# Start-up work moved into the static job lists, and 24 expert tiles instead of 16 placed in them

### What does this kernel compute?

```python
x = L0_attn_x
mod = (_silu(L0_c) @ L0_wmod).reshape(L0_c.shape[0], 6, 1, -1)
sa, ca, ga, sb, cb, gb = (mod[:, 0], ..., mod[:, 5])
ga = (2 * (ga >= 0) - 1) * jnp.maximum(jnp.abs(ga), 0.25)     # gb likewise
h = _layernorm(x, axis=-1) * (1 + ca) + sa
x = x + ga * _L0_attn_ref(h, wq, wk, wv)
h = _layernorm(x, axis=-1) * (1 + cb) + sb
x = x + gb * _L0_ffn_ref(h, w_gate, w_up, w_down)    # blockwise FP4 of activations and of weights
mod = (_silu(L1_c) @ L1_wmod)...                     # the same for layer 1
h = _layernorm(x, axis=-1) * (1 + ca) + sa
x = x + ga * _L1_attn_ref(h, ...)                    # shaped attention, 16 heads
h = _layernorm(x, axis=-1) * (1 + cb) + sb
x = x + gb * _L1_ffn_ref(h, ...)                     # attention, then 8 experts, the top 2 for each token
```

### Which lines change?

The prologue's pieces become jobs of an eighth lane, `start_jobs`. The load of the first `x` is issued first of all, then what the modulation needs, then the other weights. The fills of the token lists become a job after the first loads. The matmuls of the modulation run in three pieces, each when its weights are there. The quantisation of each weight matrix is cut into three DVE jobs, which write their temporaries into another buffer, and its transposes into two PE jobs. The modulation's arithmetic is done for four gates at once. `EARLY` goes from 16 to 24, so 47 tiles are left for the loop, and the scheduler's lane weights and switch prices have new values.

```diff
-EARLY = 16
+EARLY = 24
...
+def start_jobs():
+
+    jobs = [job("act", "cs", cost=0.3, kind="silu", after=[("wmod_in", 0)])]
+    for k in range(3):
+        jobs.append(job("pe", "modp", k, cost=4.0, after=[("cs",), ("wmod_in", k)], kind="f32", banks="pair"))
+        jobs.append(job("dve", "mod_out", k, cost=1.3, after=[("modp", k)], frees=("modp", k)))
+    jobs.append(job("dve", "mods", cost=7.0, after=[("mod_out", 2)]))
+    jobs.append(job("sp", "mod_store", cost=0.4, lag=2.2, after=[("mods",)]))
+    jobs.append(job("sp", "modc_in", 0, cost=0.4, lag=2.5, after=[("mod_store",), ("x_in", 0)]))
+    jobs.append(job("sp", "fills", cost=6.0, lag=14.0, after=[("modc_in", 0)]))
+    for m in range(3):
+        for k in range(3):
+            jobs.append(job("dve", "wquant", m, k, cost=(9.5, 4.9, 4.8)[k] * (1, 1, 0.72)[m],
+                            after=[("raw_in", m), ("mod_store",)]))
+        for c in range(2):
+            jobs.append(job("pe", "wturn", m, c, cost=1.3 if m < 2 else 1.6 - 0.8 * c, after=[("wquant", m, 2)], kind="f32", banks="pair"))
+            jobs.append(job("act", "wturn_out", m, c, cost=1.0 if m < 2 else 1.2 - 0.6 * c, after=[("wturn", m, c)], frees=("wturn", m, c)))
...
-    jobs = [job("sp", "x_in", n, cost=0.8, lag=6.0, after=[("sums_out", n - 1, 3), ("alpha", n - 1, 3)] * (n > 0) + [("base_out", n - 3)] * (n > 2)
+    jobs = [job("sp", "x_in", n, cost=3.7, lag=3.0 if n else 2.2, after=[("mod_store",)] * (n == 0) + [("sums_out", n - 1, 3), ("alpha", n - 1, 3)] * (n > 0) + [("base_out", n - 3)] * (n > 2)
...
-WEIGHTS = (0.8, 0.573, 1.261, 0.933, 1.25, 0.977, 0.586)
-TURN = {"pe": 13.0, "act": 3.0}
+WEIGHTS = (0.8, 0.602, 1.576, 0.933, 1.25, 1.075, 0.446, 0.754)
+TURN = {"pe": 10.0, "act": 10.0}
...
+INPUTS = {("x0_in",): 6.0, ("wmod_in", 0): 10.0, ("wmod_in", 1): 13.0, ("wmod_in", 2): 16.0, ("weights_in",): 34.0,
+          ("raw_in", 0): 22.0, ("raw_in", 1): 25.0, ("raw_in", 2): 28.0}
...
         def _(sp):
+            sp.dma_start(x[0][:], A["x"][0].rearrange("(t p) d -> p t d", p=P)).then_inc(s_x, 16)
...
-            sp.wait_ge(s_modw, 1)
-            sp.dma_start(mod_d, mod_rows[0:B].rearrange("b m d -> b (m d)")).then_inc(s_mods, 16)
-            sp.wait_ge(s_mods, 16)
-            sp.wait_ge(s_wc, 3)
+            def mod_store():
+                sp.wait_ge(s_modw, 1)
+                sp.dma_start(mod_d, mod_rows[0:B].rearrange("b m d -> b (m d)")).then_inc(s_mods, 16)
...
-            for m in range(3):
-                dve.wait_ge(s_wld[m], 16)
+            def wquant(m, k):
...
-                raw, tmp, c = blocks(raw_bufs[m]), blocks(qT_flat), blocks(kT_flat)
+                raw, tmp, c = blocks(raw_bufs[m]), blocks(quant_t), blocks(quant_c)
+                if k == 0:
+                    if m == 0:
+                        dve.wait_ge(s_mods, 16)
+                    dve.wait_ge(s_wld[m], 16)
```

More of the change, by code:

```diff
@@ L93, in turned_jobs @@
     return jobs
+def start_jobs():
[14 more added lines that the diff above has]
+            jobs.append(job("act", "wturn_out", m, c, cost=1.0 if m < 2 else 1.2 - 0.6 * c, after=[("wturn", m, c)], frees=("wturn", m, c)))
+    jobs.append(job("pe", "bturn", cost=0.2, after=[("weights_in",)], kind="f32", banks="side"))
+    jobs.append(job("dve", "bturn_out", cost=0.3, after=[("bturn",)], frees=("bturn",)))
+    return jobs
 def attention0_jobs(n):
-    jobs = [job("sp", "x_in", n, cost=0.8, lag=6.0, after=[("sums_out", n - 1, 3), ("alpha", n - 1, 3)] * (n > 0) + [("base_out", n - 3)] * (n > 2)
+    jobs = [job("sp", "x_in", n, cost=3.7, lag=3.0 if n else 2.2, after=[("mod_store",)] * (n == 0) + [("sums_out", n - 1, 3), ("alpha", n - 1, 3)] * (n > 0) + [("base_out", n - 3)] * (n > 2)
                 + [("values", 2 * GROUPS * (n - 2) + GROUPS - 1)] * (n > 1))]
     for half in range(2):
-        jobs.append(job("dve", "stats1", n, half, cost=1.5 + 0.7 * half, after=[("x_in", n)]))
+        jobs.append(job("dve", "stats1", n, half, cost=1.5 + 0.7 * half, after=[("x_in", n) if n else ("x0_in",)]))
     jobs.append(job("pool", "root_l", n, 0, cost=2.9, after=[("stats1", n, 1)]))
@@ L105, in attention0_jobs @@
                         + [("sums_add", n - 1, 3), ("split_c", 2 * n - 2, 7)] * (n > 0)))
-    jobs += turned_jobs("turn1", n, lambda half: [("ln1", n, half)] + [("qk1", n - 1, 7)] * (n > 0), 0.8)
+    jobs += turned_jobs("turn1", n, lambda half: [("ln1", n, half), ("x_in", n)] + [("qk1", n - 1, 7)] * (n > 0), 0.8)
     for u in range(8):
-        jobs.append(job("pe", "qk0", n, u, cost=1.72, after=[("turn1_out", n, 2 * (u % 2) + 1)], kind="f32", banks="side"))
+        jobs.append(job("pe", "qk0", n, u, cost=1.72, after=[("weights_in",), ("turn1_out", n, 2 * (u % 2) + 1)], kind="f32", banks="side"))
         jobs.append(job("act", "qk0_out", n, u, cost=0.62, after=[("qk0", n, u)], frees=("qk0", n, u)))
@@ L137, in rounding_jobs @@
         if i % 2:
-            jobs.append(job("dve", "round_a", n, i // 2, cost=3.6, after=[("ln2", n, i)]))
+            jobs.append(job("dve", "round_a", n, i // 2, cost=3.6, after=[("ln2", n, i)] + [("wquant", 2, 2)] * (n == 0)))
             jobs.append(job("dve", "round_c", n, i // 2, cost=3.1, after=[("round_a", n, i // 2)]))
@@ L150, in ffn_jobs @@
         if t < TT:
-            jobs.append(job("pe", "ffn_gate", n, t, cost=2.38, after=[("turn2_out", n, 3)], kind="f32", banks="pair"))
+            jobs.append(job("pe", "ffn_gate", n, t, cost=2.38, after=[("turn2_out", n, 3)] + [("wturn_out", 0, 1), ("bturn",)] * (n == 0 and t == 0), kind="f32", banks="pair"))
             jobs.append(job("act", "silu", n, t, cost=0.8, kind="silu", after=[("ffn_gate", n, t)] + [("hidden_a", n, t - 2)] * (t > 1),
                             frees=("ffn_gate", n, t)))
-            jobs.append(job("pe", "ffn_up", n, t, cost=2.38, after=[("turn2_out", n, 3)], kind="f32", banks="pair"))
+            jobs.append(job("pe", "ffn_up", n, t, cost=2.38, after=[("turn2_out", n, 3)] + [("wturn_out", 1, 1)] * (n == 0 and t == 0), kind="f32", banks="pair"))
             jobs.append(job("dve", "hidden_a", n, t, cost=4.0, after=[("silu", n, t), ("ffn_up", n, t)]
@@ L164, in ffn_jobs @@
                                 + [("down", n, t - 2)] * (t > 1), frees=("turn_h", n, t, k)))
-            jobs.append(job("pe", "down", n, t, cost=2.6, after=[("turn_h_out", n, t, 1)], kind="f32", banks="side"))
+            jobs.append(job("pe", "down", n, t, cost=2.6, after=[("turn_h_out", n, t, 1)] + [("wturn_out", 2, 1)] * (n == 0 and t == 0), kind="f32", banks="side"))
             jobs.append(job("dve", "ffn_out", n, t, cost=1.6 + 0.7 * (t == TT - 1), after=[("down", n, t)], frees=("down", n, t)))
@@ L428, in __init__ @@
         self.at = [{eng: 0 for eng in ENGINES} for _ in lanes]
-        self.end, self.free_at = {("modc_in", 0): 0.0}, {eng: 0.0 for eng in ENGINES}
+        self.end, self.free_at = dict(INPUTS), {eng: 0.0 for eng in ENGINES}
         self.start = {}
@@ L559, in lanes_of @@
     lanes.append(tile_jobs())
+    lanes.append(start_jobs())
     return lanes
@@ L778, in build @@
         BR = NE * HC
-        braw = hT[0:BR, 0, 0:P]
+        braw = ks[0][:].rearrange("p a g t -> p (a g t)").bitcast(F32)[0:BR, 0:P]
+        er_flat = er[:].rearrange("p a n -> p (a n)")
+        quant_t, quant_c = er_flat[:, 0:WG * D], er_flat[:, WG * D:2 * WG * D]
         mod_rows = er[:].rearrange("p a n -> p (a n)")[:, 0:(2 * MODS + 2) * D].rearrange("p (m d) -> p m d", d=D)
@@ L793, in build @@
         s_wq = sem("ffn_weight_quantised")
-        s_wt = sem("ffn_weight_turned")
-        s_wc = sem("ffn_weight_copied")
+        s_ct = sem("c_in")
+        s_wm = [sem(f"wmod{k}_in") for k in range(3)]
         s_cs = sem("silu_c_made")
-        s_modp = sem("mod_summed")
         s_modw = sem("mod_rows_made")
@@ L913, in _ @@
         def _(sp):
+            sp.dma_start(x[0][:], A["x"][0].rearrange("(t p) d -> p t d", p=P)).then_inc(s_x, 16)
+            for L in range(2):
+                sp.dma_start(cT[:, L], A[f"cT{L}"].rearrange("(c p) b -> p c b", p=P)).then_inc(s_ct, 16)
+            for L in range(2):
+                for i in range(MP):
+                    sp.dma_start(wmod_piece(L * MP + i), A[f"wmod{L}"].rearrange("(c p) n -> p c n", p=P)[
+                        :, :, i * BANK:(i + 1) * BANK]).then_inc(s_wm[(L * MP + i) // 2], 16)
+            for i, name in enumerate(("alpha", "beta", "gamma")):
+                sp.dma_start(abg[:, i:i + 1], A[name].partition_broadcast(P)).then_inc(s_ct, 16)
+            for name, dst in (("wq", w0[:, 0]), ("wk", w0[:, 1]), ("wv", w0[:, 2])):
+                sp.dma_start(dst, A[name].rearrange("(c p) n -> p c n", p=P)).then_inc(s_w, 16)
             for m, name in enumerate(("w_gate", "w_up", "w_down")):
@@ L916, in _ @@
                   .then_inc(s_wld[m], 16)
-            for name, dst in (("wq", w0[:, 0]), ("wk", w0[:, 1]), ("wv", w0[:, 2]), ("wa", wa[:]),
+            for name, dst in (("wa", wa[:]),
```

(175 more changed lines are left out.)

20 lines of the change are left out of this document (3 added, 17 removed).

### What does the profiler show before the change?

One profiled execution on the slowest core, in us unless ns is written; L12 is line 12 of the kernel. 1 busy time (PEld: TensorE's weight loads), 2 busy tenths in 40 slices (PEclk: granted clock), 3 DMA queues, 4 the chain that ended last, 5 costly groups with the idle time before them and its releaser, 6 DMA issues.

```text
span 3036.2 us, 47854 instructions
## 1 busy us (share of the span) xinstructions
PE 2540.8 (84%) x15323; PEld 1541.6 (51%) x15324; DVE 1749.0 (58%) x3374; ACT 1278.0 (42%) x2956; POOL 794.1 (26%) x906
## 2 busy tenths in 40 slices
PE   2465779988889998889999698998758997799997
PEld 1243544445444454544445354444333476799996
DVE  7015745677765568787655778678536543233332
ACT  0211144544455554336555344565434662233332
POOL 1102331124321023724011471222430026122221
PEclk9677989989899999899999799999878998899998
DMA  3400041101420110314110030331144344566665
GB/s 108 101 0 0 1 155 22 22 1 63 147 72 22 39 27 25 125 24 153 26 42 22 31 122 22 84 85 41 51 145 113 108 119 140 140 182 181 182 179 157
DMA packets 189692, 248.97 MB, mean 82 GB/s; under 512 B 51242, under 2 KB 149354, under 8 KB 189290
## 3 DMA queue, kind: packets, MB, share of 16 engines
q1 hardware_dynamic: 173758, 227.44, 25.3%
q0 software_dynamic: 15728, 18.92, 3.7%
HBM read 167.04 MB, written 82.67 MB: 82 GB/s over the span
## 4 chain that ended last, share of the span: by engine, by line
PE 53%; issue 17%; DVE 10%; POOLq 6%; POOL 4%; DMA 4%; ACT 3%; DVEq 2%; SPq 1%; ACTq 1%
PE ps L2309 8%; PE ps L2316 7%; PE ps L2287 7%; PE ps L2239 6%; PE ps L2269 6%; DVE mcol L1961 5%; PE ps L2139 4%; PE ps L2112 3%; PE ps L2155 2%; PE ps L2121 2%; PE ps L2165 2%; POOL xs_d L1281 2%; POOL mt_d L1282 2%; DMA ks<-parts_d 1%; PE ps L2183 1%
## 5 line engine op out<-in xcount | busy, mean ns | idle before, releaser
L1461 ACT ACTIVATE er<-ps 128x512 f32<-128x512 f32 (+3 forms) x1536 | 658.0, 494 | 586.6 <-PE ps L2273 299.6
L1961 DVE TENSOR_REDUCE mcol<-ps 128x1 f32<-128x768 f32 (+6 forms) x704 | 692.9, 1026 | 233.4 <-PE ps L2242 224.1
L2239 PE MATMUL ps<-ks,qs 96*128 96x512 bf16 (+3 forms) x1536 | 397.7, 342 | 77.5 <-DVE mcol L1961 53.8
L2269 PE MATMUL ps<-qs,ks 99*128 99x512 bf16 (+3 forms) x1536 | 429.4, 339 | 35.3 <-ACT er L1461 20.1
L2287 PE MATMUL ps<-er,vg 128*32 128x512 f32 (+3 forms) x3072 | 334.2, 513 | 17.4 <-POOLq L1226 14.0
L2309 PE MATMUL ps<-xgT,w1c 128*128 128x128 f32 x2272 | 272.1, 278 | 21.2 <-DVE yo L1930 17.5
L2309 PEld LDWEIGHTS ps<-xgT,w1c 128*128 128x128 f32 x2272 | 264.8, 195 | 23.0 <-issue 22.3
L2239 PEld LDWEIGHTS ps<-ks,qs 96*128 96x128 bf16 x1536 | 124.8, 100 | 288.2 <-DVE mcol L1961 174.9
L2316 PE MATMUL ps<-W2s,midT 128*128 x1136 | 260.9, 383 | 9.3 <-issue 3.8
L2269 PEld LDWEIGHTS ps<-qs,ks 99*128 99x128 bf16 x1536 | 146.5, 99 | 237.1 <-ACT er L1461 139.9
L2316 PEld LDWEIGHTS ps<-W2s,midT 128*128 128x128 f32 x1136 | 213.0, 192 | 38.3 <-issue 11.5
(11 more groups left out here) (308 smaller groups left out, 3614.4 us busy)
## 6 DMA issues: line engine op xcount, KB each, us to landing
w1c<-in_W SPq DMA_DIRECT2D x71, 1024.0 KB
parts_d<-split_p SPq DMA_DIRECT2D x64, 384.0 KB, 2.6
qs<-parts_d SPq DMA_DIRECT2D x64, 384.0 KB, 5.4
ks<-parts_d SPq DMA_DIRECT2D x64, 384.0 KB, 6.5
parts_d<-split_p SPq DMA_DIRECT2D x64, 256.0 KB, 2.8
xg<-xs_d SPq DMA_DIRECT2D x71, 128.0 KB
parts_d<-split_p SPq DMA_DIRECT2D x64, 128.0 KB, 2.8
W2s<-in_W SPq DMA_DIRECT2D x8, 1024.0 KB, 10.5
```

The source lines that it names most:

```text
L1461: act.activation(er[:, piece % ER, off:], ps[:, bank, off:], ACT.Exp, scale=SCALE1).then_inc(s_read["act"], 1)
L1961: dve.reduce_max(units, part, AX.X, negate=True).then_inc(s_read["dve"], 1)
L2239: mm = pe.matmul(part, qs[slot][0:STACK, half, hh, qt % 4 * P:(qt % 4 + 1) * P], ks[slot][0:STACK, lo // BANK, hh, 0:n], start=True, stop= ...
L2269: mm = pe.matmul(ps[:, bank, off:], ks[slot][0:STACK + NPART, kt // 4, hh, kt % 4 * P:(kt % 4 + 1) * P], qs[slot][0:STACK + NPART, qc, hh, ...
```

### What were the times without the change?

| quantity | kernel before |
|---|---|
| median time | 3041.08 us |
| the profiled execution's own time | 3037.94 us |
| its span | 3036.2 us |
| PE busy | 2540.8 us (84%) |
| DVE busy | 1749.0 us (58%) |
| ACT (ScalarE) busy | 1278.0 us (42%) |
| POOL busy | 794.1 us (26%) |
| mean granted PE clock | 0.919 of full speed |
| instructions | 47854 |

### Faster or slower?

Faster: a run takes 1.6% less time than it did.

The changed kernel took 2990.86 us (median of 4 runs, 2985.27 to 3000.67) against 3039.86 us for the kernel before on the same chip: a ratio of 0.9844, 95% interval 0.9823 to 0.9864. That is 49 us less; 80 us less was forecast.

The account below looks back on a forecast made before the run. At the start no compute engine was taken to bound the kernel; the first x waited behind the fills on the DMA queues. 3041 - 78 (start) + 10 (quantisation) - 12 (tiles) = 2961 us, range 2925 to 2998.

Parts of the forecast that it names:

- The start, forecast 78 us earlier: Kernel start: with fills and weight quantisation off the path, loads end near 35 us, first transpose at 43 us, 78 earlier.
- Quantisation in the first attention's way, charged 10 us: First attention: about 45 us of quantisation on DVE, some pieces ahead of a softmax maximum, cost 10 us.
- The new order may cost or give some 15 us; I count 0: All engines' lists: the newly drawn order may cost or give some 15 us; counted as 0.
- the shift should last to the end: Stages after the start: they have no fixed time to meet, so the 78 us shift should last to the end.
- The tiles, credited 12 us: Behind the lists: eight more tiles fill some of PE's idle 14.8 and 13.4 us; credited 12 us.

### Why was the prediction right in direction and range and too large by 31 us?

**The main cause.** The kernel became 49 us faster because the first attention no longer waits for the fills of the token lists, the weight quantisation and the loads behind them: its first projection starts at 51.7 us instead of 122.6, a lead of 71 us. With the start-up change and the old number of tiles the kernel took 2993.55 us; with the 24 tiles alone it took 3042.77 us, against 3039.69 for the kernel before, measured beside them. The start is all of the gain, and with the old order of all other jobs kept it gave 59 us (2979.96 against 3038.64 us).

**The start, forecast 78 us earlier: mis-sized, measured 71.** I had put the end of the loads near 35 us and the first transposes at 43 us. The transposes came at 32 us, ahead of that, but they no longer bound anything: the copies behind them need the modulation columns. The store of the rows went out at 37.7 us, when SyncE had issued the last load; the rows themselves were ready at 37.4 us. Store and read-back took until 50.1 us, 12.4 us in all, where I had left 8 us. The columns, the only part of the read-back that the copies read, had landed by 44.7 us; the other 5.4 us went by because the wait in front of the copies is for all seven transfers of the read-back, three broadcast rows among them. That is the piece that I had not seen; what an earlier start of the copies would bring, no run shows.

**Quantisation in the first attention's way, charged 10 us: right size by luck, for the most part another cause.** From the first projection to the first prefix sums the kernel before took 265.2 us and the changed one 275.8 us, 10.6 us more. With the quantisation's arithmetic left out (41 us of DVE work less) it took 274.2 us, and the kernel took 2992.26 us, no gain. With the weight transposes and their copies moved behind the first attention it took 269.9 us, so 5.9 of the 10.6 us are the transposes' and copies', which I had charged nothing and which the fixed order of PE and ACT had put between the attention's own steps. Another 2.2 us are the first projections, which took 16.32 us instead of 14.11. They started after PE had stood nearly idle, at a granted clock of 0.50, the lower of its two levels (1.2 GHz):

```profile
44.00:52.00 8.00, 0.32 (x1) 0.35 (x2) 7.70 (x5) 1.86 (x3) 0.00 (x0) 0.50 0.91 273
```

The first matmul took 1194 ns where the median of the 32 is 593. In the kernel before, the transposes just ahead of them had started at the lower clock (426 ns each in the mean, 274 in the changed kernel). The Trainium skill's page "TensorE: Matmul & The Clock Gate", under "What's actually happening", has PE at one of these two rates, the lower after idling; the two durations here, a ratio of 2.01, agree. The last 2.5 us are about what the quantisation can cost: with the transposes out of the way it stood ahead of the second row maximum, which then came 11.85 us behind the first instead of 9.61. So the step as I had argued it, DVE's pieces ahead of a softmax maximum, exists and is worth some 2 us, not 10.

**"The new order may cost or give some 15 us; I count 0": it cost 10 to 14 us.** With the old order kept and only the start-up jobs slotted in, the kernel took 2979.96 us; with the same 16 tiles in the newly drawn order 2993.55 us. Drawing the order with the old lane weights did not help (2994.08 us, with 24 tiles). Drawing anew, not the weights, costs the time. In the stretch of the traces where the two part, PE waits 27.2 us instead of 20.1 for GpSimd's rounding ahead of a feed-forward stage, because the new order puts more of GpSimd's other jobs, sends of tokens above all, ahead of it. It also works 7.0 us longer there on the same matmuls, at a granted clock of 0.90 instead of 0.92; but the changed kernel has the longer wait at a clock of 0.93, so this second part is not shown to come from the order. The step "the shift should last to the end" failed in part: with the old order the lead was 62 us at the first prefix sums and 55 at the end, with the new one 60 and 50.

**The tiles, credited 12 us: nothing.** I read 28 us of idle PE time behind the lists as room for them. In the chain of waits GpSimd makes that room: it sends tokens up to 2563 us and then issues the additions one after another. More tiles did not fill it. After the change PE was still idle for 14.7 and 12.2 us in the two stretches that I had read. The stage ahead of it keeps PE 94% to 99% busy, so 8 tiles took 59 us in the lists, and saved 58 us in the loop.

**The sum.** 71 (start) - 11 (first batch element) - 8 (later lists) - 2 (up to and through the tile loop) gives 50 us; 49 us were measured. Against the forecast that is 7 us less at the start, 1 us more in the first attention, no 12 us from the tiles and 10 us lost to the later lists. All four err the same way, and the time lies 7 us inside the upper end of the range.

### What carries over to other kernels?

A shift won ahead of a fixed order lasts only as long as the order is kept: when the scheduler draws all lists anew, price the redraw by itself, by holding the old order and slotting in only the new jobs. Idle time of an engine is room for more work only if the engine that makes the idleness can also serve that work; here, by the chain of waits, GpSimd's sends and additions made it. Work moved under another stage is charged where it sits between dependent steps, not by its length: 41 us on DVE cost under 2 us, while short transposes and copies in front of the softmax steps cost 6 us. And a wait on a count of transfers ends with the last of them: here it held the copies ahead of the first projection 5.4 us beyond the landing of the columns that they read.

### What did the runs show of the hardware?

The same matmuls of the same stretch, from the fourth batch element's first projection to the third's last projections (1608 to 1621 records), took PE 258.6 us at a granted clock of 0.93, 261.4 us at 0.92 and 265.7 and 266.1 us at 0.90, in four kernels with the same newly drawn order there (one profile of each). So a difference of 7 us between two profiles of this kernel can be PE's clock alone, as much as the whole effect of moving the transposes.

GpSimd's first mask multiplication in the first attention took 2.20 us beside the quantisation on DVE and 0.45 us with the quantisation's arithmetic left out.
